# Projections of a whole batch from rounded parts with the stores moved to mid-batch, and the feed-forward tail reordered

**Profiler page.** How to read it: one execution, slowest core, us unless ns; L and a number is a source line. 1 busy time by engine, 2 the same in 40 slices (tenths; PEclk the granted TensorE clock), 3 DMA queues, 4 the chain that set the end, 5 groups by cost and what they waited for, 6 DMA issues and landing times.

```text
span 502.2 us, 10365 instructions
## 1 busy us (share of the span) xinstructions
PE 446.0 (89%) x3518; PEld 338.9 (67%) x3518; DVE 342.4 (68%) x958; ACT 353.7 (70%) x609; POOL 286.4 (57%) x238
## 2 busy tenths in 40 slices
PE   2882999998979999899999999889997899999997
PEld 1560568766656876566687766666665589797987
DVE  5475876777857767786776789678988562626261
ACT  5264996789876668988666899779998371808070
POOL 2039193799997179999717999879740050202020
PEclk9997799999999999999999999999999799999999
DMA  7958899769997666999956699997932000101011
GB/s 239 355 220 188 225 299 315 231 205 314 336 319 235 192 205 207 294 347 301 307 191 203 203 291 335 305 325 249 348 127 84 1 0 2 43 0 42 1 42 43
DMA packets 71304, 102.60 MB, mean 204 GB/s; under 512 B 4566, under 2 KB 37846, under 8 KB 71254
## 3 DMA queue, kind: packets, MB, share of 16 engines
q1 hardware_dynamic: 70818, 101.56, 64.0%
q10 hardware_dynamic: 436, 0.39, 0.4%
HBM read 87.26 MB, written 14.68 MB: 203 GB/s over the span
## 4 chain that ended last, share of the span: by engine, by line
PE 57%; POOL 16%; DVE 9%; issue 8%; ACT 7%; DMA 2%; DVEq 0%; SPq 0%; ACTq 0%; POOLq 0%
PE bank_t L922 11%; PE bank_c L933 8%; POOL ring L535 8%; PE bank_s L907 6%; PE bank_t L1028 5%; PE bank_c L1044 5%; PE bank_m L1044 5%; PE bank_m L848 4%; ACT scores L708 3%; PE bank_m L962 3%; PE bank_m L855 2%; POOL scores L560 2%; PE bank_s L912 2%; DMA ring<-in_fside_Bx16xSxS 2%; PE bank_s L1028 2%
## 5 line engine op out<-in xcount | busy, mean ns | idle before, releaser
L1244 DVE CUSTOM_DVE_ANT_0 scores<-bank_s,ring 128x512 f32<-128x512 f32 x256 | 169.7, 685 | 63.6 <-PE bank_s L912 29.0
L708 ACT ACTIVATE scores<-scores,row_low 128x512 f32<-128x512 f32 x256 | 177.9, 721 | 43.3 <-DVE row_low L1244 41.1
L535 POOL TENSOR_TENSOR ring<-ring,mask_add 128x1024 f32<-128x1024 f32 x90 | 193.7, 2153 | 0.0
L922 PE MATMUL bank_t<-cst,scores 128*128 128x128 f32 x1024 | 154.7, 274 | 4.8 <-ACT probs L717 3.3
L922 PEld LDWEIGHTS bank_t<-cst,scores 128*128 128x128 f32 x1024 | 126.5, 142 | 40.8 <-ACT scores L708 9.1
L907 PE MATMUL bank_s<-stack_k,stack_q 96*128 96x512 bf16 x256 | 99.9, 390 | 18.9 <-DVE row_low L1244 9.7
L717 ACT ACTIVATE probs<-bank_t 128x512 f32<-128x512 f32 x160 | 93.8, 586 | 7.9 <-PE bank_t L922 7.9
L1254 DVE COPY probs<-bank_t 128x512 f32<-128x512 f32 x96 | 65.8, 686 | 1.2 <-PE bank_t L922 1.2
L933 PE MATMUL bank_c<-probs,V 128*32 128x256 f32 x1024 | 63.6, 390 | 3.0 <-DVE ctx_tok L1269 3.0
L1361 DVE TENSOR_TENSOR gT_parts<-g_now,gT_parts 128x512 fp32r<-128x512 f32 x32 | 23.7, 770 | 43.5 <-ACT gT_parts L788 43.3
L907 PEld LDWEIGHTS bank_s<-stack_k,stack_q 96*128 96x128 bf16 x256 | 25.1, 98 | 39.9 <-DVE row_low L1244 23.0
(11 more groups left out here) (132 smaller groups left out, 536.0 us busy)
## 6 DMA issues: line engine op xcount, KB each, us to landing
ring<-in_fside_Bx16xSxS SPq DMA_DIRECT2D x128, 512.0 KB, 6.6
stack_q<-term_rows SPq DMA_DIRECT2D x16, 384.0 KB, 4.4
stack_k<-term_rows SPq DMA_DIRECT2D x16, 384.0 KB, 6.0
term_rows<-parts SPq DMA_DIRECT2D x14, 384.0 KB, 5.3
term_rows<-parts SPq DMA_DIRECT2D x14, 256.0 KB, 5.1
term_rows<-parts SPq DMA_DIRECT2D x17, 128.0 KB, 4.9
probs<-in_x SPq DMA_DIRECT2D x4, 512.0 KB, 9.6
w_raw<-in_L_cond_W SPq DMA_DIRECT2D x2, 1024.0 KB, 6.8
```

The lines of the kernel that those rows point to most:

```text
L535: pool.tensor_tensor(src, src, mask_add[:, bass.ds(b * NT + q, 2), :], ALU.add).then_inc(masked, 1)
L708: act.activation(scores[:, u % NSC, :], scores[:, u % NSC, :], ACT.Exp, scale=-1.0, bias=row_low[:, u % NSC:u % NSC + 1]).then_inc(exped, 1)
L922: mm = pe.transpose(t_bank(b, u)[:, P * k:P * k + P], scores[:, u % NSC, P * k:P * k + P], ident)
L1244: dve.tensor_tensor_reduce(out=scores[:, u % NSC, :], in0=s_bank(b, u)[:, :], in1=ring[:, slot_of(b, c), u % 4 // 2, u % 2, :], scale=-1.0 ...
```

**Old kernel.**

| | us |
|---|---|
| median of 3 runs (501.29 to 501.94) | 501.62 |
| the profiled execution's own time | 504.1 |
| its span in the trace | 502.2 |
| PE busy | 446.0 (89%) |
| PEld busy | 338.9 (67%) |
| DVE busy | 342.4 (68%) |
| ACT busy | 353.7 (70%) |
| POOL busy | 286.4 (57%) |

**Computes.**

```python
x = rotate(x, theta, phi)                       # pairs of features, an angle per batch
emb = silu(sin_emb(timestep)) @ W_ada + b_ada
scale, shift = split(emb[:, None, :], 2)
x = ln(x) * (1.0 + scale) + shift
q, k, v = heads(x @ Wq + bq), heads(x @ Wk + bk), heads(x @ Wv + bv)
scores = einsum('bhqd,bhkd->bhqk', q / sqrt(16), k) + attention_bias   # bias: 4 x 16 x 512 x 512
scores = where(src_mask, -inf, scores)
ctx = einsum('bhqk,bhkd->bhqd', softmax(scores), v)
x = x + (merge(ctx) @ Wo + bo)
h = ln(x) * g2 + beta2
return x + gelu2(h @ W1 + b1) @ W2 + b2         # gelu2(x) = x * sigmoid(1.702 x)
```

**Change tried.** The input of a whole batch is turned at once into two banks' worth of 512 columns, and rounded to fp32r with the rest kept beside it; the weights are split in the same way ahead of the batches. Queries and keys are then projected per 128 output rows, with 512 tokens as the moving side and three products of parts, and values per 128 tokens likewise. The casts and rests work on one projection of 512 tokens; the stores of half the heads' parts follow when those are ready, at loads 14 and 16 in place of 16 and 19. In the opening GpSimd no longer waits for the rests ahead of its part of the rotation, and the first half's parts are stored after two of the four projections. After the last batch, w1's parts are made by GpSimd while attention still runs, the last product with V follows the last copies with less between, the second half of the last output projection moves behind the first two products with w1, and the normalised h is made a batch ahead. The two parts of w2 lie side by side, so that one 512-column matmul takes both against the rounded part of g, and a 256-column matmul adds the rest of g; VectorE adds the two halves of the bank with two instructions per 128 tokens.

```diff
-TURN_AT = [16, 11, 11]
-VQ_AT = [19, 24, 29, 34]
-K_AT = [22, 27, 32, 37]
+TURN_AT = [[13, 16], [11, 19], [11, 19]]
+SIDE_AT = [22, 25, 28, 31]
+SIDES = [0, 2, 1, 3]
+V_AT = [34, 37]
+NFULL = 3
+NV = NT // 2
...
-STORE_AT, STACK_AT, STACK2_AT = [16, 19], 17, [7, 11]
+STORE_AT, STACK_AT, STACK2_AT = [14, 16], 17, [7, 11]
...
+W1_LOADS = [12, 13]
...
+        w2_parts = sb("w2_parts", [P, NF, 2, D], F32R)
...
         def store_parts(eng, b, i):
 
 
+            eng.wait_ge(rest2, NT * b + 2 * i + 2)
+            eng.wait_ge(cast2, NT * b + 2 * i + 2)
             if i == 0:
 
-                eng.wait_ge(rest2, NT * (b + 1))
-                eng.wait_ge(cast2, NT * (b + 1))
-                if not isinstance(b, int) or b > 0:
+                if b > 0:
                     for j in range(2):
                         eng.wait_ge(stacked[j], b * (2 * MOVES * 16))
             for side, part, lo, hi, step in STORES:
                 m = 2 * side + i
                 n = (hi - lo) // step + 1
                 eng.dma_start(term_rows[m, :, lo:hi + 1:step, :],
-                              parts[:, part, m:m + 1, :].broadcast_to([P, n, S])).then_inc(stored, 16)
-
-        def first_rest(eng, s, t):
-
-            eng.wait_ge(qk_out, 2 * s + 2)
+                              parts[:, part, m:m + 1, :].broadcast_to([P, n, S])).then_inc(stored[i], 16)
+
+        def first_rest(eng, s, m):
+
+            full = qk_full[:, s % NFULL, :]
             eng.wait_ge(cast1, s + 1)
-            if not isinstance(s, int) or s > 1:
-                eng.wait_ge(cast2, s - 1)
-                eng.wait_ge(rest2, s - 1)
-            eng.tensor_tensor(qk_rest[:, t % 2, :, :], qk_full[:, t % 2, :, :], parts[:, 0, :, P * t:P * t + P], ALU.subtract)\
-                .then_inc(rest1, 1)
-
-        def second_rest(eng, s, t):
+            eng.tensor_tensor(full, full, parts[:, 0, m, :], ALU.subtract).then_inc(rest1, 1)
+
+        def second_rest(eng, s, m):
 
             eng.wait_ge(rest1, s + 1)
             eng.wait_ge(cast2, s + 1)
-            eng.tensor_tensor(parts[:, 2, :, P * t:P * t + P], qk_rest[:, t % 2, :, :], parts[:, 1, :, P * t:P * t + P],
-                              ALU.subtract).then_inc(rest2, 1)
+            eng.tensor_tensor(parts[:, 2, m, :], qk_full[:, s % NFULL, :], parts[:, 1, m, :], ALU.subtract).then_inc(rest2, 1)
 
...
             pool.wait_ge(minus_done, 3)
-            pool.wait_ge(rest2, NT - 1)
             for b in range(2, B):
                 pool.wait_ge(x_in[b], 16)
                 for i in range(4):
                     turn_sine(b, i)
+            pool.wait_ge(w_split, 3)
+            pool.memset(V[:, :, :, :], 0.0).then_inc(ready, 1)
+            pool.wait_ge(ready, 3)
+            pool.memset(V[:, :, :, ONE:ONE + 1], 1.0).then_inc(ready, 1)
             pool.wait_ge(rest2, NT)
...
+            pool.wait_ge(w1_in, 16)
+            pool.wait_ge(summed, (B - 1) * UNITS + 4 * W1_LOADS[0] + 4 + FREE_S)
+            for c in range(NC):
+                pool.tensor_copy(w1_parts[:, 0, c, :], w1_raw[:, c, :]).then_inc(w1_high, 1)
+            pool.wait_ge(summed, (B - 1) * UNITS + 4 * W1_LOADS[1] + 4 + FREE_S)
+            for c in range(NC):
+                pool.wait_ge(w1_high, c + 1)
+                pool.tensor_tensor(w1_parts[:, 1, c, :], w1_raw[:, c, :], w1_parts[:, 0, c, :], ALU.subtract).then_inc(w1_split, 1)
+
+            pool.wait_ge(b2_in, 16)
+            def add_b2(b):
+
+                pool.wait_ge(h_done, (b + 1) * NT)
+                dst = X[:, NT * b:NT * b + NT, :]
+                pool.tensor_tensor(dst, dst, b2_row[:, :].rearrange("p (o d) -> p o d", o=1).broadcast_to([P, NT, D]),
+                                   ALU.add).then_inc(yb_done, 1)
+
+            add_b2(0)
             pool.wait_ge(w2_high, 1)
-            pool.tensor_tensor(w2_parts[:, 1, :, :], w2_raw[:, :, :], w2_parts[:, 0, :, :], ALU.subtract).then_inc(w2_split, 1)
-
-            pool.wait_ge(rows_in, 16 * 6)
-
-            def add_b2(b, first=False):
-                if first:
-                    pool.wait_ge(y_done, B * 2 + FREE_1)
-                    pool.wait_ge(turned, B * UNITS + FREE_SC)
-                else:
-                    pool.wait_ge(o_done, b * 2)
-                pool.tensor_tensor(yb[:, :, :], X[:, bass.ds(b * NT, NT), :],
-                                   b2_row[:, :].rearrange("p (o d) -> p o d", o=1).broadcast_to([P, NT, D]),
-                                   ALU.add).then_inc(yb_done, 1)
-
-            add_b2(0, first=True)
-            with pool.Fori(1, B) as b:
+            pool.wait_ge(hT_split, NC)
+            for f in range(0, NF, 2):
+                pool.tensor_tensor(w2_parts[:, f:f + 2, 1, :], w2_raw[:, f:f + 2, :], w2_parts[:, f:f + 2, 0, :],
+                                   ALU.subtract).then_inc(w2_split, 1)
+            for b in range(1, B):
                 add_b2(b)
...
+            def round_xT(n, c, bank):
+                act.wait_ge(x_turned, NC * n + c + 1)
+                if n == 0:
+                    act.wait_ge(row_done, 2)
+                    act.wait_ge(normed, NT)
+                elif n == 1:
+                    act.wait_ge(shifted_x, 1)
+                act.wait_ge(v_proj, NV * n)
+                act.activation(xT_high[:, c, :], bank[:, :], ACT.Copy).then_inc(xT_rounded, 1)
...
+            def turn_x(n, c, bank):
+
+                for t in range(NT):
+                    mm = pe.transpose(bank[:, P * t:P * t + P], X[:, n * NT + t, P * c:P * c + P], ident)
+                mm.then_inc(x_turned, 1)
+
+            def xT_part(j):
+                return xT_low if j else xT_high
+
+            def project_side(m, bank):
 
                 for c in range(NC):
-                    mm = pe.transpose(bank_m[:, at + P * c:at + P * c + P], X[:, s, P * c:P * c + P], ident)
-                mm.then_inc(x_turned, 1)
-
-            def slice_side(s, t, side, bank, at):
-
-                for m in range(2):
+                    for i, j in PAIRS:
+                        mm = pe.matmul(bank[:, :], w_qk_parts[:, i, c, P * m:P * m + P], xT_part(j)[:, c, :],
+                                       start=(c == 0 and (i, j) == PAIRS[0]), stop=(c == NC - 1 and (i, j) == PAIRS[-1]))
+                mm.then_inc(qk_proj, 1)
+
+            def project_v(h, bank):
+
+                for t in range(2):
+                    at = P * (2 * h + t)
                     for c in range(NC):
-                        n = 2 * side + m
-                        mm = pe.matmul(bank[:, at + P * m:at + P * m + P], w_qk[:, c, P * n:P * n + P], xT[:, t % 2, c, :],
-                                       start=(c == 0), stop=(c == NC - 1))
-                mm.then_inc(qk_proj, 1)
-
-            def slice_v(s, t, bank, at):
-
-                for c in range(NC):
-                    mm = pe.matmul(bank[:, at:at + D], xT[:, t % 2, c, :], w_v[:, c, :], start=(c == 0), stop=(c == NC - 1))
+                        for i, j in PAIRS:
+                            mm = pe.matmul(bank[:, D * t:D * t + D], xT_part(j)[:, c, at:at + P], w_v_parts[:, i, c, :],
+                                           start=(c == 0 and (i, j) == PAIRS[0]), stop=(c == NC - 1 and (i, j) == PAIRS[-1]))
...
+            def turn_rows(n, c):
+
+                if c == 0:
+                    pe.wait_ge(shifted_x, n)
+                    pe.wait_ge(y_done, (n - 1) * 2 - 1 + FREE_1)
+                    pe.wait_ge(v_out, NV * n)
+                else:
+                    pe.wait_ge(y_done, (n - 1) * 2 + FREE_1)
+                    pe.wait_ge(xT_out, NC * n + c)
+                turn_x(n, c, bank_m)
+
+            def query_or_key(n, i):
+
+                if i == 0:
+                    pe.wait_ge(xT_out, NC * n + NC)
+                pe.wait_ge(qk_out, NT * n + i)
+                project_side(SIDES[i], bank_m)
+
+            def values(n, h):
+
+                pe.wait_ge(qk_out, NT * n + NT)
+                pe.wait_ge(v_out, NV * n + h)
+                project_v(h, bank_m)
...
+                    if first and f == 1:
+                        back_turn(B - 1, 1)
+                    if first and f == 2:
+                        project_out(B - 1, 1)
                     if not first or f >= 4:
                         pe.wait_ge(gelu_done, b * NF + f - 4 + 1)
...
                 if not last:
                     turn_h(b + 1)
                 if first:
-                    pe.wait_ge(w2_split, 1)
-                else:
-                    pe.wait_ge(o_done, b * 2)
+                    pe.wait_ge(w2_split, NF // 2)
                 for t in range(NT):
-                    if first and t == NT // 2:
+                    bank = pair[t % 2]
+                    if first and t == 1:
                         pe.wait_ge(y_done, B * 2 + FREE_1)
+                    if not first or t > 1:
+                        pe.wait_ge(o_done, b * NT + t - 1)
                     for f in range(NF):
                         if t == 0:
```

(131 more changed lines are left out.)

296 lines of the change are left out of this document (127 added, 169 removed).

**After the run.** The edit cost 1.6% of the run time.

| | before | after |
|---|---|---|
| median, us | 501.59 (501.29 to 501.94, 4 runs) | 509.38 (508.89 to 510.54, 4 runs) |
| span in the trace, us | 502.2 | 508.8 |
| PE busy, us | 446.0 | 437.2 |

The ratio is 1.0158, with a 95% interval from 1.0138 to 1.0179: the change makes the kernel slower by 7.8 us, or 1.6%, though TensorE has 8.8 us less to do. That is clear of the noise, but under the 2% from which a change is called slower here.

A forecast was written before the change was run, and what follows sets the result against it. The prediction took TensorE to bound the batches and feed-forward part, and a chain over GpSimd the opening. Savings of 6, 7, 5 and 4 us summed to 22, giving 480 us, between 470 and 490.

The forecast's parts named there:

- The opening: Start of the kernel: GpSimd can start its rotation share when x has landed, first stores go earlier; 6 us of 18 saved.
- such a slowdown: Opening: GpSimd running beside VectorE's projection work slows it; the reason for taking only 6 us of the 18.
- The batches: Projections inside attention: new matmuls cost 8.4 us against 10.6, 2.2 us less in each of three batches, about 7.
- Earlier subtractions and stores: Late in a batch: should loosen GpSimd's chain, but DMA engines are already busy for 0.84 there; counted as nothing.
- The end of attention: Before the first product with w1: w1's copies leave, half the output projection moves behind the first products; net 5 us saved.
- The wait for ScalarE's table load: After the first products with w1: TensorE must later wait for this load, already counted in the net 5 us.
- The feed-forward part: Early h saves about 1.5 us in two batches, matmuls 0.4 in each of four; adds return 0.3; net 4.
- The rival: Batches: six projection steps each through one bank, units stalling 1.4 us at 18 steps, 25 us, ending at 505; chance 0.05 slower.

**Why the prediction was wrong.**

The prediction was 480 us, between 470 and 490; the kernel takes 509.4 and took 501.6. Its four terms were 6 us in the opening, 7 in the batches, 5 at the end of attention and 4 in the feed-forward part, all to the good. The first two came out with the wrong sign; the other two came near.

**The main cause.** The prediction took TensorE for what bounds the batches. The change does take 8.8 us of work from TensorE (busy 446.0 to 437.2 us), yet the four batches take 10.9 us longer, and the last scores start at 396.7 us in place of 383.4. The units are held by a chain across the engines: TensorE projects, VectorE takes the projection out of its bank, ScalarE rounds, GpSimd subtracts, and each does so at a fixed place in its own list, between the steps of attention. The new order makes VectorE wait longer: in the first three batches, with the same work, its waits grew from 61.4 to 71.6 us, 11.0 of them for a step that is new, ScalarE's rounding of the turned input (0.3 us before, for a plain copy). This is read from the traces, and no run put the rounding back. What a run shows is that TensorE is not the bound: with two thirds of the batches' projections left out, 17 us of matmuls, the span fell by 4.5 us only.

What the runs could bring back: with the opening's first stores taken off ScalarE and its rotation put behind its casts, the first scores came at 48.7 us in place of 53.7 and the kernel took 498.2 to 506.7 in place of 508.9 to 510.5. With this and one of GpSimd's subtractions moved it took 502.3, as long as the kernel before (ratio 0.9986, interval 0.9955 to 1.0017). In that kernel 2.7 us are won in the opening and 6.8 after the last scores, but the batches still take 8.0 us more than before.

**The opening: 6 us expected, 2.5 lost.** The step said that GpSimd would start its part of the rotation earlier and the first stores would go out earlier. Both happened: GpSimd started at 21.9 us in place of 33.7, and the first stores were issued at 30.3 in place of 37.0. Before, GpSimd was indeed the path: VectorE waited 5.0 us for its adds. The step that failed was to take nothing else for a path behind it. After the change VectorE's own list is: from 38.9 us to the first scores at 53.7 it has no gap that the profile shows, while GpSimd is done at 45.3. That list is late for two reasons. ScalarE left its casts (its roundings to bf16 parts) after the second one, to issue three stores (3.1 us) and do two rotations (1.4 us), and VectorE stood still for 5.1 us; putting those behind the casts brought 5.0 us back, so this is shown. And two rotations of VectorE that met GpSimd's adds took 2.35 and 2.78 us in place of 0.67 each, 3.8 us more. The prediction had allowed for such a slowdown without a number of its own; no run took it away.

**The batches: 7 us expected, 10.9 lost.** The price was right: TensorE's busy time on the projections of batch 1 fell from 12.8 to 9.9 us, where 2.2 us less was expected (all its work in batch 1 fell by 1.2 us only, 82.15 to 80.97). That TensorE bounds the batches was the step that failed, as said above. Earlier subtractions and stores, which the prediction counted at nothing, cost something. Three losses stand in place of the gain.
- From the 24th to the 64th unit of a batch the kernel after takes 53.4 us, and took 52.0 or 50.4. GpSimd prepares the masks and also makes the subtractions for the projections, in one order; one subtraction stood ahead of the mask of unit 36 while its cast came at unit 33. Moving that one brought units 32 to 40 from 15.3 to 13.5 us, so this wait is shown; they took 10.9 before, and the other 2.6 us are not accounted for by a run.
- What it brought came back where the next batch begins, because TensorE there waits for parts that are stored and loaded back: 7.0 us over three batches in place of 0.9, and the kernel with that one subtraction moved was no faster (511.4 us). In the changed kernel that load lands 9.7 us after its issue, with both groups of stores ahead of it, against 6.1 us before. That the mid-batch stores cost this is read from the traces; a kernel that moves them alone was not tried.
- Units 8 to 24 of batch 0 take 26.6 us in place of 22.6. Turning the input later brought 1.0 of the 4.0 back, and the clock is not most of it (with full clock they took 26.0). VectorE waits there for the turned input to be rounded by ScalarE, 5.9 us in two waits, and 3.4 us with the later turn; the longest, 4.6 us, stands where the kernel before waits 2.7 us for scores. These waits are in the trace of every run and no run took them away, so their share stays open. In batches 1 and 2 they take 2.5 us each, while units 8 to 24 take no more than 0.3 us more than before.

GpSimd's load is at most a small part. With its subtractions cut to half, 4 us less per batch, the time was 507.8 us. Only with these and TensorE's products cut together did 11.7 us go from the span, more than the 2.4 and 4.5 of each alone: projection, cast, subtraction and mask form one chain across the engines, and where one link is cut, the wait moves to the next.

**The end of attention: 5 us expected, about 3 won.** From the last scores to the first product with w1 it is 10.5 us in place of 18.9, more than was expected. Part of this was not in the prediction at all: in the kernel before TensorE's granted clock was at half from 388.0 to 394.8 us, having fallen while TensorE stood idle for 3.0 us, and after the change it stays full there. By the rows of the two chains the same 32 matmuls with V took 3.64 us and then 1.93, and the eight turns of h 1.90 and then 1.02, so an estimate of 2.6 us of the gain is the clock's. The wait for ScalarE's table load, which the prediction named, and the output projection that moved there give back 5.2 us before the next batch starts (28.6 us in place of 23.4). That the result came near is in part luck.

**The feed-forward part: 4 us expected, about 3.6 won.** The batches follow each other after 23.7 and 22.9 us in place of 24.9, and the last one wins 0.3.

**The rival.** The way to slower that the prediction named, units stalled for 1.4 us at each of 18 projection steps (505 us), came near in time and was half right in kind: VectorE does wait for the projections that it takes out of the bank, 15.1 us in twelve waits, but the kernel before had 10.7 us of these too. The wait for the rounded input, 11.0 us, and those for GpSimd's masks, 7.1 us, were not in it. It was given a chance of 0.05 because the sum was made of TensorE's work.

**What to carry to other kernels.**

An engine that is busy for 90% need not be what the stretch waits for: before work is taken from it, look at who ends the waits of the others in that stretch, and count how many units lie between a result and the first instruction that stands behind it in another engine's program. Work that is put into the middle of a list (a store's issue, a rotation, a subtraction) costs all that stands behind it. And a wait that is removed is worth only the slack of the next chain, which the trace shows already: here the load of the next batch's parts, which landed 0.1 to 0.8 us ahead of the first product that needs it.

**What the runs showed of the hardware.**

VectorE's rotation of 128x256 with two inputs in SBUF took 0.67 us alone and 2.35 and 2.78 us beside GpSimd's adds of 128x1024, from the timeline of the changed kernel:

```profile
40.22 5.05 POOL L579 TENSOR_TENSOR X<-X,scores 128x1024 f32<-128x1024 f32 x2 [5.42 <-DVE parts L438]
40.70 2.35 DVE L1147 SCALAR_TENSOR_TENSOR X<-probs,sincos,X 128x256 f32<-128x256 f32 x1
...
42.97 2.78 DVE L1147 SCALAR_TENSOR_TENSOR X<-probs,minus,X 128x256 f32<-128x256 f32 x1
45.66 0.67 DVE L1147 SCALAR_TENSOR_TENSOR X<-probs,sincos,X 128x256 f32<-128x256 f32 x1
```

The two adds end at 42.57 and 45.27 us, and each of the two slow rotations ends 0.5 us after one of them. The Trainium skill, SBUF — State Buffer, section "SBUF: two separate sides", describes this as a lock: of a VectorE instruction with two SBUF inputs and a GpSimd instruction that reads SBUF, the one that starts first keeps the shared ports for its whole length. For the adds the trace agrees, with 2.35 and 2.78 us against 0.67. For GpSimd's multiplications of 128x256, which read one tensor and run without a break from 21.9 to 32.8 us, it does not: VectorE's four subtractions of two tensors in SBUF in that stretch took 0.68 to 1.03 us, against 0.69 alone, though each began inside a multiplication of 1.4 to 1.8 us. GpSimd's spans in a profile are rough, so this is a reading and not a test.
